# LayerNorm 1 of half 1 on VectorE, late loads behind later transfers, and inputs laid out in 2 KB runs

### Which function is being tuned?

```python
x = L0_attn_inputs
x = x + _layernorm(_L0_attn_ref(_layernorm(x, axis=-1), L0_attn_W_q, L0_attn_b_q, L0_attn_W_k, L0_attn_b_k, L0_attn_W_v, L0_attn_b_v, L0_attn_W_o, L0_attn_b_o), axis=-1)
x = x + _layernorm(_L0_ffn_ref(_layernorm(x, axis=-1), L0_ffn_w_gate, L0_ffn_w_up, L0_ffn_w_down), axis=-1)
# attention: causal softmax(q k^T / sqrt(16)) v, output projection and bias
# ffn: (silu(x wg^T) * (x wu^T)) wd^T with int8-valued weights times 1/127, 256 -> 768 -> 256
```

### What does the change do?

Half 1's LayerNorm 1 moves from ScalarE (scale and shift) to VectorE (subtract and multiply), as in half 0, so VectorE no longer makes negated means for it and GpSimd no shifts. The host permutes x, the key, query, value and output weights and the residual rows so that what one partition gets lies in one run of 2 KB in HBM instead of two of 1 KB; the data in the chip's memory are the same. The output weights and bias are loaded behind the shift transfer of batch (1, 1), and the residual rows in two halves behind those of (1, 6) and (1, 7), instead of all right behind half 0's stacks. The bias of the values joins the small early load. Filler group 2 has ten products instead of eight, while the planner counts six. Some assumed lengths and landing times change, and the table `URGENCY` is replaced by another of the same kind (left out here), so `plan()` gives other orders on every engine.

```diff
-WARM_BETWEEN = (1, 4, 8, 3, 2)
+WARM_BETWEEN = (1, 4, 10, 3, 2)
...
-    return (k == "ln1") == (X == 1) or k == "ln2"
+    return k == "ln2" or k != "ln1" and X == 0
...
             add(("ln1_scale", *k), "gpsimd", (1200 if shifted("ln1", X) else 800) if X else 680, ("ln1_stat", *k), ("ln1_scale", X, 0) if i else None)
-            if X:
-                add(("ln1_norm", *k), "scalar", 1000, ("ln1_scale", *k), ("ln1_norm", X, 0) if i else None)
-            else:
-                add(("ln1_norm", *k), "vector", 660, ("ln1_scale", *k), ("ln1_norm", X, 0) if i else None)
+            add(("ln1_norm", *k), "vector", 660, ("ln1_scale", *k), ("ln1_norm", X, 0) if i else None)
...
-    add(("bo_hi",), "scalar", 500, ("x1_load", 1))
+    add(("bo_hi",), "scalar", 500, ("wo_load",))
...
-    add(("wo_hi",), "scalar", 585, ("x1_load", 1))
+    add(("wo_hi",), "scalar", 585, ("wo_load",))
...
-        add((f"max{X}", *k), "tensor", width * 0.42 + 10, *[s for x in range(X + 1) for s in t if s[:3] == ("stack", x, h // MH)],
+        add((f"max{X}", *k), "tensor", width * 0.42 + 28, *[s for x in range(X + 1) for s in t if s[:3] == ("stack", x, h // MH)],
...
-        add(("st", *u), "tensor", 230, ("shift", X, batch_of(*u)), ("st", *UNITS[n - 1]) if n else ("ones",),
+        add(("st", *u), "tensor", 250, ("shift", X, batch_of(*u)), ("st", *UNITS[n - 1]) if n else ("ones",),
...
-    add(("x1_load", 0), "sync", 500, ("ones",), *[x for x in t if x[:2] == ("stack", 0)], wire=2000)
-    add(("x1_load", 1), "sync", 1700, ("x1_load", 0), wire=900)
+    add(("wo_load",), "sync", 1050, LATE_BEHIND[0], wire=1300)
+    for X in range(HALVES):
+        add(("x1_load", X), "sync", 500, LATE_BEHIND[1 + X], wire=1300)
...
-            add(("wvt_out", X, k), "scalar", 285, ("wvt", X, k), ("attn", was) if X else None, ("x1_load", 1))
+            add(("wvt_out", X, k), "scalar", 285, ("wvt", X, k), ("attn", was) if X else None)
...
-        add(("attn", X), "tensor", 1960, *[(name, X, k) for k in range(DT) for name in ("wvt_out", "wvt_low")], ("bo_lo",), ("wo_lo",))
+        add(("attn", X), "tensor", 1800, *[(name, X, k) for k in range(DT) for name in ("wvt_out", "wvt_low")], ("bo_lo",), ("wo_lo",))
...
-                    add((k + "_norm", X, i), "vector", 510 if k == "ln2" else 480 if k != "ln3" else 340, (k + "_scale", X, i), ("x1_load", 0))
+                    add((k + "_norm", X, i), "vector", 510 if k == "ln2" else 480 if k != "ln3" else 340, (k + "_scale", X, i), ("x1_load", X))
...
-                        add((k + "_add", X, i), "gpsimd", 715, (k + "_norm", X, i), ("x1_load", 0))
+                        add((k + "_add", X, i), "gpsimd", 715, (k + "_norm", X, i), ("x1_load", X))
...
-            add(("gu", X, n), "tensor", 1030 * size, ("xt_hi", X), ("xt_lo", X), ("wide_known",), ("w_conv", 3), prev and ("gu", *prev))
+            add(("gu", X, n), "tensor", 970 * size, ("xt_hi", X), ("xt_lo", X), ("wide_known",), ("w_conv", 3), prev and ("gu", *prev))
...
-    add(("warm", 2), "tensor", 216 * WARM_BETWEEN[2], ("T", 1, 1))
+    add(("warm", 2), "tensor", 1296, ("T", 1, 1))
...
-LANDING = {"x_load": 1900, "wp_load": 1900, "small": 1900, "ones": 1300, "x1_load": 1800, "w_load": 1800, "stack": 1250, "shift": 950, "store": 1350}
+LANDING = {"x_load": 1900, "wp_load": 1900, "small": 1900, "ones": 1300, "x1_load": 1800, "wo_load": 1800, "w_load": 1800, "stack": 1450, "shift": 1300, "store": 1350}
...
+LATE_BEHIND = (("shift", 1, 1), ("shift", 1, 6), ("shift", 1, 7))
...
-        bqk_sb = sb("bqk_sb", [2, DT], F32)
+        bqk_sb = sb("bqk_sb", [3, DT], F32)
...
-        x1_loaded = sem("x1_loaded")
+        x1_loaded = [sem("x1_loaded" + str(X)) for X in range(HALVES)]
...
-                    sp.dma_start(x_in[:, X, 2 * n:2 * n + 2], rows.rearrange("(t p) d -> p t d", p=P)).then_inc(x_loaded[X][n], 16)
+                    sp.dma_start(x_in[:, X, 2 * n:2 * n + 2], rows.rearrange("(p t) d -> p t d", p=P)).then_inc(x_loaded[X][n], 16)
...
-                    sp.dma_start(wp_raw[:, n], w.rearrange("(k p) n -> p k n", p=P)).then_inc(wp_loaded[n], 16)
+                    sp.dma_start(wp_raw[:, n], w.rearrange("(p k) n -> p k n", p=P)).then_inc(wp_loaded[n], 16)
...
-                elif kind == "x1_load" and a[0] == 0:
-                    sp.dma_start(x1[:].rearrange("p x t d -> p (x t) d"), x_own_in.rearrange("(t p) d -> p t d", p=P))\
-                      .then_inc(x1_loaded, 16)
                 elif kind == "x1_load":
+                    X, = a
+                    sp.dma_start(x1[:, X], x_own_in[X * ROWS_Q:(X + 1) * ROWS_Q].rearrange("(p t) d -> p t d", p=P)).then_inc(x1_loaded[X], 16)
+                elif kind == "wo_load":
                     sp.wait_ge(zeroed, 5)
                     sp.dma_start(bo_sb[0:2 * HIGH_ROW:HIGH_ROW], bo).then_inc(late_loaded, 16)
-                    sp.dma_start(wo_sb[:], wo.rearrange("(k p) n -> p k n", p=P)).then_inc(late_loaded, 16)
-                    sp.dma_start(bv_sb[:], bv).then_inc(late_loaded, 16)
+                    sp.dma_start(wo_sb[:], wo.rearrange("(p k) n -> p k n", p=P)).then_inc(late_loaded, 16)
                 elif kind == "w_load":
...
-                elif kind == "ln1_norm":
-                    X, i = a
-                    act.wait_ge(scales_done["ln1", X, i], 1)
-                    for t in range(2 * i, 2 * i + 2):
-                        nc.scalar.activation(x_in[:, X, t], x_in[:, X, t], ACT.Identity, **ln_scalars("ln1", X, t)).then_inc(xh_done[X], 1)
...
-                    act.wait_ge(late_loaded, 16 * 3)
-                    nc.scalar.activation(wv_a[:, k], banks("wvt", X, k)[0][:, 0:ROWS_Q], ACT.Identity, bias=bv_sb[:, k:k + 1])\
+                    act.wait_ge(small_loaded, 16 * 2)
+                    nc.scalar.activation(wv_a[:, k], banks("wvt", X, k)[0][:, 0:ROWS_Q], ACT.Identity, bias=bqk_sb[:, 2, k:k + 1])\
                       .then_inc(wv_high, 1)
...
+    def by_partition(rows, tiles):
+        return np.asarray(rows).reshape(-1, tiles, P, rows.shape[-1]).transpose(0, 2, 1, 3).reshape(rows.shape)
...
-        "wq": rows_e_h(L0_attn_W_q), "wk": rows_e_h(L0_attn_W_k),
-        "bqk": np.concatenate([bias_e_h(L0_attn_b_q), bias_e_h(L0_attn_b_k)], 1),
-        "wv": np.asarray(L0_attn_W_v).transpose(1, 0, 2).reshape(D, -1),
-        "wo": np.asarray(L0_attn_W_o).T, "bv": np.asarray(L0_attn_b_v).reshape(DT, P).T, "bo": np.stack([np.asarray(L0_attn_b_o)] * 2),
+        "wq": by_partition(rows_e_h(L0_attn_W_q), DT), "wk": by_partition(rows_e_h(L0_attn_W_k), DT),
+        "bqk": np.concatenate([bias_e_h(L0_attn_b_q), bias_e_h(L0_attn_b_k), np.asarray(L0_attn_b_v).reshape(DT, P).T], 1),
+        "wv": by_partition(np.asarray(L0_attn_W_v).transpose(1, 0, 2).reshape(D, -1), DT),
+        "wo": by_partition(np.asarray(L0_attn_W_o).T, DT), "bo": np.stack([np.asarray(L0_attn_b_o)] * 2),
         "wg": np.asarray(L0_ffn_w_gate).T, "wu": np.asarray(L0_ffn_w_up).T, "wd": np.asarray(L0_ffn_w_down).T,
...
-        maps.append({**shared, "x_keys": np.ascontiguousarray(x[seq][position]),
-                     "x_own": np.ascontiguousarray(x[seq, odd::2]), "valid": is_valid})
+        maps.append({**shared, "x_keys": np.ascontiguousarray(by_partition(x[seq][position], 2)),
+                     "x_own": np.ascontiguousarray(by_partition(x[seq, odd::2], QT)), "valid": is_valid})
```

More of the change, by code:

```diff
@@ L191, in tasks @@
             k = (X, i)
-            add(("ln1_stat", *k), "vector", 1050 if X == 0 else 1110, ("x_load", X, i), ("ln1_stat", X, 0) if i else None)
+            add(("ln1_stat", *k), "vector", 1050, ("x_load", X, i), ("ln1_stat", X, 0) if i else None)
             add(("ln1_scale", *k), "gpsimd", (1200 if shifted("ln1", X) else 800) if X else 680, ("ln1_stat", *k), ("ln1_scale", X, 0) if i else None)
-            if X:
-                add(("ln1_norm", *k), "scalar", 1000, ("ln1_scale", *k), ("ln1_norm", X, 0) if i else None)
-            else:
-                add(("ln1_norm", *k), "vector", 660, ("ln1_scale", *k), ("ln1_norm", X, 0) if i else None)
+            add(("ln1_norm", *k), "vector", 660, ("ln1_scale", *k), ("ln1_norm", X, 0) if i else None)
         for i in range(2):
@@ L439 @@
[L439 to L450, removed]
@@ L451 @@
-    ("KQ_p1", 1, 1): 40880, ("KQ_p2", 1, 1): 218, ("stack", 1, 1, 1, 1): -68720, ("stack", 1, 1, 2, 0): 212, ("stack", 1, 1, 2, 1):
-    117, ("V", 1): 654, ("V_out", 1): 35, "bo_hi": -13708, "bo_lo": -1339, "wo_hi": -1859, "wo_lo": -7623, ("max0_read", 0, 0):
[10 rows of a table removed]
-    ("turn_out", 0, 0): 6580, ("shift", 0, 0): -30248, ("split", 0, 1): 1922, ("turn", 0, 1): 18679, ("shift", 0, 1): 43947,
-    ("split", 0, 2): 582, ("turn", 0, 2): 1760, ("turn_out", 0, 2): -11108, ("split", 0, 3): -57378, ("turn", 0, 3): -895,
@@ L465 @@
[L465 to L468, removed]
@@ L501 @@
-    1, 3): -382, ("hid_lo", 1, 3): 1591, ("down3", 1): 40, ("store", 1, 0): -10277, ("store", 1, 1): -6658, ("warm", 3): -541,
-    ("warm", 4): -631,
```

(60 more changed lines are left out.)

23 lines of the change are left out of this document (removed), and 47 rows, old and new, of the table URGENCY.

### Where does the old version spend its time?

The page is one execution under the profiler, slowest core; times in us unless marked ns, Lnnn a source line. Parts: engine busy times, 40 slices in busy tenths (PEclk is TensorE's granted clock), DMA queues, the critical chain, the costliest instruction groups (busy, mean ns, idle before and its releaser), DMA issues.

```text
span 126.2 us, 3270 instructions; the slowest of 8 cores (123.0 to 126.2 us)
## 1 busy us (share of the span) xinstructions
PE 111.8 (89%) x1041; PEld 76.5 (61%) x1041; DVE 90.5 (72%) x257; ACT 83.3 (66%) x171; POOL 66.4 (53%) x170
## 2 busy tenths in 40 slices
PE   1999983989898998999999999999999799999910
PEld 0358951966554545656654455664856499999800
DVE  2788934547997799897859999773545589527872
ACT  4066794225956846698999995999999505636600
POOL 7555999633999594653410720361287046640950
PEclk9999999689999999999999999999999999999985
DMA  2964987760454544304125030300000000000022
GB/s 69 240 157 141 202 217 195 212 186 4 126 143 114 147 113 120 126 5 133 39 89 167 5 126 0 89 1 1 8 0 0 0 5 5 0 5 0 0 88 83
DMA packets 11648, 10.61 MB, mean 84 GB/s; under 512 B 1871, under 2 KB 11438, under 8 KB 11630
## 3 DMA queue, kind: packets, MB, share of 16 engines
q1 hardware_dynamic: 11246, 9.59, 28.2%
q0 software_dynamic: 384, 0.79, 2.2%
HBM read 4.99 MB, written 0.52 MB: 44 GB/s over the span
## 4 chain that ended last, share of the span: by engine, by line
PE 60%; DMA 10%; DVE 9%; ACT 7%; issue 5%; POOL 5%; SPq 3%; DVEq 1%; ACTq 0%
PE psum L1404 13%; PE psum L1363 12%; PE psum L1383 11%; PE psum L1296 11%; PE psum L1285 7%; DMA x_in<-in_x_keys 5%; ACT probs L1171 4%; DMA q_stack<-part_q 3%; POOL q_stack L750 2%; POOL rstd L835 2%; DVE junk L1002 2%; DVE stats L931 2%; PE psum L1412 1%; DMA q_stack<-max_t 1%; PE psum L1434 1%
## 5 line engine op out<-in xcount | busy, mean ns | idle before, releaser
L1002 DVE CUSTOM_DVE_ANT_0 junk<-psum,mask 128x256 bf16<-128x256 f32 (+1 forms) x64 | 49.2, 819 | 10.7 <-PE psum L1363 7.8
L1171 ACT ACTIVATE probs<-psum 128x512 f32<-128x512 f32 x64 | 34.8, 630 | 5.2 <-PE psum L1383 5.1
L1363 PE MATMUL psum<-k_stack,q_stack 96*128 96x512 bf16 (+1 forms) x96 | 24.2, 346 | 2.4 <-DMA q_stack<-part_q 1.9
L1383 PE MATMUL psum<-q_stack,k_stack 99*128 99x256 bf16 (+3 forms) x192 | 23.3, 247 | 1.6 <-DMA q_stack<-max_t 0.8
L1383 PEld LDWEIGHTS psum<-q_stack,k_stack 99*128 99x128 bf16 x192 | 14.5, 97 | 11.3 <-DVE row_max L1002 2.6
L835 POOL TENSOR_TENSOR rstd<-moments,neg_half 128x1 f32<-128x1 f32 (+1 forms) x16 | 10.7, 667 | 18.1 <-DVE moments L935 18.0
L1404 PE MATMUL psum<-probs,v_all 128*32 128x256 f32 (+2 forms) x320 | 16.9, 341 | 0.0
L884 POOL CAST max_part<-row_max 128x4 bf16<-128x4 f32 (+2 forms) x14 | 2.6, 188 | 20.7 <-DVE row_max L1002 20.7
L1404 PEld LDWEIGHTS psum<-probs,v_all 128*32 128x32 f32 x320 | 9.0, 109 | 6.9 <-issue 2.3
L900 POOL TENSOR_SCALAR_AFFINE_SELECT probs<-probs 128x256 f32<-128x256 f32 x24 | 9.2, 416 | 6.4 <-ACT probs L1171 6.3
L1363 PEld LDWEIGHTS psum<-k_stack,q_stack 96*128 96x128 bf16 x96 | 7.5, 97 | 7.8 <-issue 2.8
(11 more groups left out here) (147 smaller groups left out, 225.8 us busy)
## 6 DMA issues: line engine op xcount, KB each, us to landing
k_stack<-part_k SPq DMA_DIRECT2D x24, 128.0 KB, 2.4
x_in<-in_x_keys SPq DMA_DIRECT2D x4, 256.0 KB, 5.0
q_stack<-part_q POOLq DMA_DIRECT2D x12, 64.0 KB, 3.3
q_stack<-part_q SPq DMA_DIRECT2D x12, 64.0 KB, 2.1
w_int<-in_wg SPq DMA_DIRECT2D x4, 192.0 KB, 2.8
w_int<-in_wu SPq DMA_DIRECT2D x4, 192.0 KB, 2.5
w_int<-in_wd SPq DMA_DIRECT2D x6, 128.0 KB, 2.4
x<-in_x_own SPq DMA_DIRECT2D x1, 512.0 KB, 5.3
```

Of the source, the lines that this page charges most:

```text
L1002: nc.vector.tensor_tensor_reduce(out=junk[:, at % 2, 0:n], in0=scores, in1=mask[:, S - n:], scale=1.0, scalar=MASKED, op0=ALU.add, op1=ALU ...
L1171: nc.scalar.activation(prob_unit(X, g, q, hh)[:, 0:columns(X, q)], banks("st", *a)[0][:, 0:columns(X, q)], ACT.Exp, scale=HD ** -0.5)\
L1363: ins = nc.tensor.matmul(bank[half][:, 0:width], q_stack[0:TERM_ROWS, X, h, t * P:(t + 1) * P], k_stack[0:TERM_ROWS, half, h, 0:width], st ...
L1383: ins = nc.tensor.matmul(to[:, at:at + n], k_stack[0:SCORE_ROWS, j // KT, g * GROUP + h, (j % KT) * P:(j % KT + 1) * P], q_stack[0:SCORE_R ...
```

### What were the times without the change?

| | us |
|---|---|
| median of 3 executions (127.16 to 128.23) | 128.01 |
| the profiled execution's own time | 128.01 |
| its span, slowest core (all cores 123.0 to 126.2) | 126.2 |
| TensorE busy | 111.8 (89%) |
| VectorE busy | 90.5 (72%) |
| ScalarE busy | 83.3 (66%) |
| GpSimd busy | 66.4 (53%) |

### What was expected?

The prediction took a chain of latencies as the bound for the first 25 us, then TensorE to about 100 us. Its terms, 0.3 + 0.4 + 0.2 = 0.9 us, led from 128.0 to 127.1 us, range 125.7 to 128.7.

### What happened to the run time?

The edit saved 3.7% of the run time.

The changed kernel takes 123.19 us (median of 4, 123.05 to 123.45) against 128.12 us before (median of 4, 127.16 to 128.34): a ratio of 0.963, 95% interval 0.958 to 0.968. It is 4.9 us faster. Executions over 1.5% above the fastest of their kernel are left out of the ratios here, but stand in the medians.

The account below looks back on a forecast made before the run.

Parts of the forecast that it names:

- TensorE is the bound from 25 to 100 us, and only a gap closed helps there: From 25 to about 100 us TensorE bounds, 29.63 of 30 us in one stretch; only an earlier start or closed gap helps.
- The static orders as a risk only: All engines' orders are planned anew; if VectorE's first max comes 0.9 us later and no gain arrives, 128.9 us.
- The layout brings 0.3 us at the first projection: At the kernel's start, 2 KB runs halve the packets of x and weights: 0.3 us off the first projection.
- The norm off ScalarE and the wait for the query stack, 0.4 us: Before the first maxima, half 1's norm on VectorE frees ScalarE: 0.4 us off TensorE's 1.93 us wait for queries.
- Late loads give half 1's stacks 0.2 us: Residual rows' load moves behind late shifts, so half 1's stacks share the DMA engines with less: 0.2 us gained.
- Two more fillers cost nothing: The two extra filler products run inside what is left of TensorE's wait for a stack of queries, at no cost.
- The end is as before: The kernel's end, which the FFN sets, does not change.

### Why was the prediction wrong?

The main cause of the measured outcome is the new order of the tasks on all engines together with three parts that fit it: the 2 KB layout, the late loads and half 1's norm on VectorE. Neither does it alone. By the median span of the cores, the kernel before has 124.05 us; with the new orders but the old layout, early loads and ScalarE's norm it is 123.05 us; with the three parts in the old orders 124.4 us, no gain; with both 121.1 us. (The times, by the slowest core, are 128.12, 125.39, 129.66 and 123.19 us; in the kernel before and with the parts alone TensorE's clock fell on some core in many executions.) Two things moved. TensorE's idle time between the first maximum and the FFN was 3.85 us before, 3.70 us with the parts alone, 2.98 us with the orders alone, 1.98 us with both. And the first maximum came at 20.24 us before, at 20.50 us with the parts alone, at 20.96 us with the orders alone, at 19.71 us with both.

The prediction forecast 127.1 us, 125.7 to 128.7; the time is 123.19 us. Step by step:

- **TensorE is the bound from 25 to 100 us, and only a gap closed helps there.** The sentence is right, and its use was wrong: it rested on one window, 60 to 90 us, where TensorE is busy 29.63 of 30 us. Outside it there were gaps: on a core with full clock, TensorE was busy 8.48 of 10 us from 30 to 40 us and 9.09 of 10 us from 90 to 100 us. The sum took nothing for them.
- **The static orders as a risk only.** This is the step that failed. The prediction named the new plan solely as the way to a slower kernel and gave it no term in the sum. It was the largest term: the stretch between the first maximum and the FFN became 2.05 us shorter on the typical core, 1.43 us of it by the new orders alone. Two waits of TensorE went. One is a wait of 0.7 us for VectorE's scaled values near the end of the attention, on all eight cores before and on none with the new orders, with or without the other parts. The other is for the maxima: in the old order the first score products stood too close behind the small transfer that brings them. On core 1, one issued at 28.50 us was waited for until 30.42, another took 2.89 us to land and cost TensorE 0.90 us. Over the cores these waits were 1.1 us on average before, 1.15 us with the parts alone, 0.7 us with the orders alone and 0.1 us with both. The old plan assumed about 1.8 us from issue to landing (790 + 60 + 950 ns), the new one 2.15 us, and puts half 1's second projection in between. The new plan is not shorter by its own count: evaluated, `plan()` ends at 121.8 us for the kernel before and at 121.7 us for the kernel after. That its assumed lengths lie closer to what happens is the likely reason for the gain; it was not tested apart from the order.
- **The layout brings 0.3 us at the first projection.** Nearly right, with scatter: over ten profiled executions of different kernels it starts 0.22 us earlier with 2 KB runs, between the kernels before and after 0.02 us earlier. With 1 KB runs put back into the kernel after, the typical core lost 0.6 us. The time was 124.70 us, 1.5 us more; how much of the rest comes from the layout was not isolated. The Trainium skill, page "DMA: Bandwidth & Descriptors", section "Specifications", has 512 B as the least transfer for line rate, by which both layouts would load alike; the ten executions differ by 0.22 us on average, and the measurement decides.
- **The norm off ScalarE and the wait for the query stack, 0.4 us.** The mechanism was right, the term too small in the new orders: with the norm back on ScalarE there, the first maximum came 0.98 us later, the typical core took 1.4 us more and the kernel 125.03 us, 1.8 us more, as the norm also delayed what ScalarE had behind it. The 1.93 us that the prediction read as TensorE's wait for a stack of queries were the slowest core's; the median over the cores was 0.65 us, and after the change most cores have no such wait. Together with the layout the forecast put the first maximum 0.7 us earlier; on the typical core it came 0.53 us earlier.
- **Late loads give half 1's stacks 0.2 us.** On the typical core about right: with the loads back early the stretch grew 0.25 us and the median span 0.4 us. The time was 124.98 us, 1.8 us more; whether the early loads make single cores late was not settled.
- **Two more fillers cost nothing.** Right: with eight the kernel took 123.58 us.
- **The end is as before.** Nearly: from the FFN's first product on it is 0.27 us shorter.
- **What the prediction did not see: the slowest core.** The time is the slowest core's. In 27 further executions of the kernel before, 14 had a core whose mean clock was under 0.98, with a median time of 129.02 us; the other 13 had 126.58 us. None of 24 executions in the new orders had such a core. From 128.12 us, 1.5 us would go with the clock (128.12 less 126.58) and 3.4 us with the rest (126.58 less 123.19). This split is worked out, not isolated. A core that waits long is late already by that wait, and the low clock comes on top: the slowest core of the profiled execution before had 1.27 us from a late first maximum and 0.91 us from the stretch in which its clock fell. With the gaps of the old order filled with products that nothing reads, no clock fell, but the time was still 127.31 against 127.61 us, as the fillers themselves delayed the first maximum by 0.5 us.

### What carries over to other kernels?

In a kernel with fixed orders, a change that brings a new plan has the plan as its first term: list TensorE's waits over the whole span, not over its best stretch, and ask of each whether the new order moves it. Read such a list on several cores: the slowest one's wait of 1.93 us was 0.65 us on the typical core. Parts such as a faster load or a norm on another engine may be worth nothing in an old order and, as the norm here, more than a microsecond in one that fits them, so they are judged together and then undone one at a time. Hold the planner's input fixed when only the program is to change, look at the end that a new plan gives by its own count (133.2 us instead of 121.8 us foretold the slow kernel), and give it transfer times from the trace, since a product placed ahead of its landing stops every product behind it.

### What did the runs show of the hardware that was not expected?

- TensorE's granted clock fell to 0.50 on single cores after waits of 1.4 and 1.9 us among busy stretches, and stayed there for some 3 to 7 us. Core 7 before, after a wait of 1.4 us for the maxima:

```profile
26.00:29.00 3.00, 1.88 (x13) 1.14 (x11) 2.20 (x10) 2.00 (x4) 1.79 (x4) 1.00 0.58 177
29.00:32.00 3.00, 2.69 (x18) 1.88 (x19) 2.44 (x11) 2.28 (x6) 1.46 (x2) 0.69 0.40 110
32.00:35.00 3.00, 3.00 (x13) 1.92 (x12) 2.99 (x13) 2.22 (x6) 2.77 (x10) 0.50 0.50 137
35.00:38.00 3.00, 3.00 (x15) 2.32 (x13) 0.24 (x4) 1.17 (x3) 2.42 (x6) 0.67 0.42 110
```

  Core 3 waited 1.6 us in the same execution, and its clock stayed at 1.00 in the windows around it, so a wait of that length does not always do it. With ten more filler products, placed in the gaps, no core had a mean clock under 0.98 in ten executions; without them 7 of 13 executions had one. The Trainium skill, page "TensorE: Matmul & The Clock Gate", section "Part 1: The HAM clock gate", names two levels, 1.2 and 2.4 GHz, and gives the lower to an idle engine. The rows show the same two levels, but the clock stood at the lower one while TensorE was busy for 3.00 of 3.00 us, after its wait.
- A transfer of a few KB is not quick because it is small: the maxima, 3 to 6 KB, took 1.81 to 4.57 us on the chains of waits of the kernel before and of the new parts in the old orders. The 4.57 us are the first such transfer on cores 4 and 7 of the kernel before, issued at 24.67 and 24.60 us while the residual rows and output weights were in flight; it is also the wait of 1.4 us of core 7 above. With those loads late none took over 3.37 us. The Trainium skill, page "DMA: Bandwidth & Descriptors", section "Anatomy of one DMA — SWDGE (gpsimd) path", has about 2.0 us as the fixed part of a transfer on GpSimd's path; these go by SyncE's queue and agree at their low end.
- While 768 KB of residual rows and output weights were in flight, GpSimd's query stacks of 64 KB landed in 3.7 us (core 1 before, 20 to 40 us), without them in 1.9 us.
